# An audio tower on one core: the stages re-ordered from halves of 32 batches to quarters of 16

**Profile.** One profiled execution on the slowest core, in us unless ns is written; L12 is line 12 of the kernel. 1 busy time (PEld: TensorE's weight loads), 2 busy tenths in 40 slices (PEclk: granted clock), 3 DMA queues, 4 the chain that ended last, 5 costly groups with the idle time before them and its releaser, 6 DMA issues.

```text
span 262.8 us, 3913 instructions
## 1 busy us (share of the span) xinstructions
PE 204.8 (78%) x1494; PEld 119.6 (46%) x1494; DVE 154.0 (59%) x338; ACT 106.8 (41%) x144; POOL 94.5 (36%) x99
## 2 busy tenths in 40 slices
PE   8699989769996165998959999755445787949795
PEld 4256546557783012454747777422021244634262
DVE  1068782579487899671877057442563856183824
ACT  2002128945361334658418926752102343124150
POOL 1003363354943855858900600254421960000000
PEclk9799999968999755599988999975555597968799
DMA  4799900000000000000000000000000000000011
GB/s 139 231 247 317 338 21 0 0 4 1 2 0 2 0 1 0 2 0 1 2 0 0 2 2 0 0 2 0 0 0 0 2 0 1 2 0 0 0 44 40
DMA packets 7170, 9.24 MB, mean 35 GB/s; under 512 B 1904, under 2 KB 6384, under 8 KB 7024
## 3 DMA queue, kind: packets, MB, share of 16 engines
q1 hardware_dynamic: 6320, 7.81, 9.9%
q10 hardware_dynamic: 832, 1.19, 1.7%
HBM read 8.47 MB, written 0.52 MB: 34 GB/s over the span
## 4 chain that ended last, share of the span: by engine, by line
PE 49%; DVE 20%; ACT 10%; issue 10%; POOL 6%; DMA 3%; SPq 0%; DVEq 0%; POOLq 0%
PE ps_P L1273 8%; PE ps_P L1242 8%; PE ps_B L1134 4%; PE ps_P L1285 4%; ACT q_sb L540 4%; PE ps_B L1378 3%; PE ps_B L1147 3%; DMA x_sb<-x 3%; PE ps_P L1202 3%; PE ps_P L1342 2%; PE ps_P L1354 2%; PE ps_B L1220 2%; DVE sq_sb L956 2%; DVE row_stat L974 2%; DVE row_stat L959 2%
## 5 line engine op out<-in xcount | busy, mean ns | idle before, releaser
L1273 PE MATMUL ps_P<-prod,x_sb 64*128 64x512 f32 x64 | 27.9, 970 | 23.6 <-DVE prod L968 23.2
L540 ACT ACTIVATE q_sb<-ps_P 128x1024 f32<-128x1024 f32 x32 | 32.4, 1024 | 29.6 <-PE ps_P L1273 15.6
L425 POOL TENSOR_TENSOR sq_sb<-sq_sb,row_stat 128x512 f32<-128x512 f32 x16 | 16.8, 1048 | 55.3 <-DVE row_stat L959 55.3
L1242 PE MATMUL ps_P<-q_sb,rot_sb 128*128 128x256 f32 x128 | 32.1, 402 | 0.4 <-ACT q_sb L540 0.4
L616 ACT ACTIVATE sq_sb<-sq_sb 128x512 f32<-128x512 f32 x16 | 10.1, 630 | 42.2 <-POOL sq_sb L428 42.2
L1242 PEld LDWEIGHTS ps_P<-q_sb,rot_sb 128*128 128x128 f32 x128 | 25.1, 204 | 4.4 <-issue 1.1
L447 POOL TENSOR_TENSOR sq_sb<-q_sb 128x512 f32<-128x512 f32 x16 | 17.2, 1106 | 25.9 <-PE ps_B L1220 21.8
L540 ACT ACTIVATE qr_sb<-ps_P 128x1024 f32<-128x1024 f32 x16 | 16.4, 1024 | 19.1 <-PE ps_P L1242 19.1
L1273 PEld LDWEIGHTS ps_P<-prod,x_sb 64*128 64x128 f32 x64 | 7.4, 276 | 34.3 <-DVE prod L968 30.1
L1202 PE MATMUL ps_P<-xs,wqT 128*128 128x512 f32 x64 | 19.2, 439 | 2.9 <-DVE xs L917 1.5
L1057 DVE TENSOR_TENSOR rot_sb<-ps_P,rot_sb 128x1024 f32<-128x1024 f32 x6 | 7.3, 1223 | 20.1 <-PE ps_P L1354 20.1
(11 more groups left out here) (155 smaller groups left out, 351.4 us busy)
## 6 DMA issues: line engine op xcount, KB each, us to landing
x_sb<-x SPq DMA_DIRECT2D x4, 512.0 KB, 8.1
x_sb<-x SPq DMA_DIRECT2D x2, 1024.0 KB, 11.6
rot_sb<-rot SPq DMA_DIRECT2D x1, 2048.0 KB, 12.9
cst<-const ACTq DMA_DIRECT2D x1, 565.0 KB, 3.6
qr_sb<-wq_t ACTq DMA_DIRECT2D x2, 256.0 KB, 7.2
woT<-wo_t SPq DMA_DIRECT2D x2, 256.0 KB, 11.2
qr_sb<-w_t SPq DMA_DIRECT2D x2, 128.0 KB, 7.0
out<-prod SPq DMA_DIRECT2D x1, 256.0 KB, 2.6
```

The lines of the kernel that those rows point to most:

```text
L425: link(nc.gpsimd.tensor_tensor(r, r, row_stat[:, n % PROB_RING, 0, :].unsqueeze(2).to_broadcast([P, H, W]), ALU.subtract))
L540: return nc.scalar.activation(o, i, ACT.Copy)
L1242: i = mm(o[:, 256 * t:256 * t + 256], rot_sb[:, 4 * k + t, :], q_sb[:, :, 4 * k + t, :, :].rearrange("p c a b -> p a c b"), start=True, st ...
L1273: i = mm(o[:, 512 * s:512 * s + 512], values_sb[r, hf, T, :], probT[r, n % 2, :], start=True, stop=True)
```

**Starting point.**

| | before |
|---|---|
| time, median of three | 266.36 us |
| time of the profiled execution | 264.58 us |
| its span | 262.8 us |
| PE (TensorE) busy | 204.8 us, 78% |
| DVE (VectorE) busy | 154.0 us, 59% |
| ACT (ScalarE) busy | 106.8 us, 41% |
| POOL (GpSimd) busy | 94.5 us, 36% |
| mean granted TensorE clock | 0.83 |
| chain of waits, shares | PE 49%, DVE 20%, ACT 10%, issue 10%, POOL 6%, DMA 3% |
| in an attention tile: row maximum (L959) | 0.69 us |
| second pass of GpSimd (L428) | 1.05 us |
| reciprocal of the sums (L975) | 0.25 us |
| transpose to keys (L968) | 0.65 us |

**Task.**

```python
# pooling: windows of 8 time steps, softmax of a learned score within each window
scores  = einsum('bwkf,of->bwko', xp, w) + b
h       = sum(xp * softmax(scores, axis=2), axis=2)          # 64 batches x 32 tokens x 64
# attention: 16 query heads, one key/value head, causal over 32 tokens
x1      = layernorm(h)
q, k, v = x1 @ wq.T, (x1 @ wkv.T)[..., :64], (x1 @ wkv.T)[..., 64:]
q, k    = rmsnorm(rope(q), q_norm_w), rmsnorm(rope(k), k_norm_w)
h       = h + softmax(mask(q @ k.T / 8)) @ v @ wo.T
# experts: 8, the two best of each token, weights renormalised
x2      = layernorm(h)
comb    = top2(softmax(x2 @ router_w.T))
h       = h + x2 + sum_e comb[:, e] * (gelu(x2 @ w1[e] + b1[e]) @ w2[e] + b2[e])
```

**Modification.** The work is done in four quarters of 16 batches, four tiles each. While quarter q is attended, quarter q+1 is turned, projected and rotated (`xT`, `kv`, `A`, `D`, `KT`, `ss`), quarter q-1 goes through output projection, second layer norm and router, and quarter q-2 through the end of its experts. Each engine's order is written out slot by slot, one slot for each tile, and the three large PSUM regions are split: P0 for scores, P1 and P2 in turn for the rest. VectorE and GpSimd take one tile through all its steps before the next. Key and rotated-query buffers are doubled by quarter, the pooling of the second half of `x` moves into the attention of the first quarter, each rotation job has eight matmuls of 128 columns instead of four of 256, and the top-2 gates are computed with an exponential in place of a tanh. The query squares of all eight head pairs are kept until one job sums them, and the sums are copied by ScalarE.

```diff
-NT = RB * W // P
+Q = 4
+NT = 4
-QB = RB // 2
+QB = B // Q
-SEG = [(0, NT), (NT, NT // 2), (NT + NT // 2, NT // 2)]
-GPSIMD_SUMS = [(2,), (1, 2, 3)]
+GPSIMD_SUMS = [(2,), (1, 3)]
@@ pe_order: TensorE
+    for q in range(Q):
+        n, r, f, g = NT * q, q + 1, q - 1, q - 2
+        add("P0", "S", n)
+        if r < Q:
+            add1("xT", r)
...
+        if n:
+            add2("PV", n - 1)
+        if g >= 0:
+            add2("cb", g, 0)
+            add2("cb", g, 1)
+        if f >= 0:
+            add2("OP", f)
+        if g >= 0:
+            add1("L2", g)
+        add("P0", "S", n + 1)
...
+            add1("kv", r)
+            add2("A", r, 0)
...
+        add2("PV", n)
+        if r < Q:
+            for i in range(1, 4):
+                add2("A", r, i)
...
+        add("P0", "S", n + 2)
+        if f >= 0:
+            add1("x2T", f)
+        if r < Q:
+            add2("D", r, 0)
...
@@ GpSimd
-                for T in range(NT + 1):
-                    if T < NT:
-                        scale(hf, T)
-                    if T >= 1:
-                        normalise(hf, T - 1)
+            for q in range(Q):
+                n, r = NT * q, q + 1
+                scale(n)
...
+                normalise(n)
+                scale(n + 1)
...
+                if r < Q:
+                    rope(r)
+                normalise(n + 1)
+                scale(n + 2)
+                if r < Q:
+                    squares(r, 0)
+                    squares(r, 2)
+                normalise(n + 2)
+                if r < Q:
+                    squares(r, 4)
+                    squares(r, 6)
...
@@ ScalarE
+                if r < Q:
+                    kv_out(r)
+                    q_out(r, 0)
+                attended_out(n)
+                if r < Q:
+                    q_out(r, 1)
+                exp_out(n + 1)
+                if r < Q:
+                    q_out(r, 2)
+                    q_out(r, 3)
+                if f >= 0:
+                    xs2_hi(f)
+                if r < Q:
+                    q_square(r, 1)
+                    q_square(r, 3)
+                    qr_out(r, 0)
...
+                attended_out(n + 1)
+                if r < Q:
+                    q_square(r, 5)
+                    q_square(r, 7)
+                exp_out(n + 2)
...
@@ VectorE
-                for T in range(NT + 2):
-                    if T < NT:
-                        by_query(hf, T)
-                    if 1 <= T <= NT:
-                        sums(hf, T - 1)
-                    if T >= 2:
-                        by_key(hf, T - 2)
+                by_query(n)
+                if q:
+                    query_scales(q)
+                if r < Q:
+                    xs_lo(r)
...
+                if q == 0:
+                    pool_sum(1, 0)
+                sums(n)
...
+                by_key(n)
+                by_query(n + 1)
+                if f >= 0:
+                    ln2(f)
...
+                sums(n + 1)
+                if g >= 0:
+                    finish(g)
+                by_key(n + 1)
...
+                by_query(n + 2)
+                if f >= 0:
+                    xs2_lo(f)
+                if r < Q:
+                    keys(r)
...
+                by_key(n + 2)
+                by_query(n + 3)
+                if f >= 0:
+                    top2(f)
+                sums(n + 3)
+                by_key(n + 3)
+                if r + 1 < Q:
+                    ln1(r + 1)
@@ TensorE, rotation
-                for t in range(4):
-                    i = mm(o[:, 256 * t:256 * t + 256], rot_sb[:, 4 * k + t, :],
+                for t in range(8):
+                    i = mm(o[:, P * t:P * t + P], rot_sb[:, 8 * k + t, :],
```

More of the change, by code:

```diff
@@ L99, in pe_order @@
     jobs = []
+    turn3, turn2, turn1 = [0], [0], [0]
     def add(region, *key):
         jobs.append((key, region))
[L104 to L117, removed]
-        for T in range(NT + 2):
[L119 to L179, removed]
-        if q == 0:
[L181 to L227, removed]
+    def add3(*key):
+        add(("P0", "P1", "P2")[turn3[0] % 3], *key)
+        turn3[0] += 1
@@ new lines, in add2, with add1 @@
+    def add2(*key):
+        add(("P1", "P2")[turn2[0] % 2], *key)
+        turn2[0] += 1
+    def add1(*key):
+        add(("B5", "B4")[turn1[0] % 2], *key)
+        turn1[0] += 1
+    add1("score", 0)
+    add3("wb", 0, 0)
+    add3("wb", 0, 1)
+    add1("hT", 0)
+    add3("wb", 0, 2)
+    add1("xT", 0)
+    add3("wb", 0, 3)
+    add3("A", 0, 0)
+    add1("hT", 1)
+    add3("A", 0, 1)
+    add3("A", 0, 2)
+    add1("kv", 0)
+    add3("A", 0, 3)
+    add1("score", 1)
+    for k in range(3):
+        add3("D", 0, k)
@@ new lines, in pe_order @@
+    add1("ss", 0)
+    add3("D", 0, 3)
+    add1("KT", 0)
+    add1("ssT", 0)
+    for q in range(Q):
[3 more added lines that the diff above has]
+            add1("xT", r)
+        if q == 0:
+            add2("wb", 1, 0)
+        if n:
[9 more added lines that the diff above has]
+        if f >= 0:
+            add1("yT", f)
+        if g >= 0:
+            add1("zT", g)
+        if r < Q:
+            add1("kv", r)
+            add2("A", r, 0)
+        if q == 0:
+            add2("wb", 1, 1)
+        add2("PV", n)
+        if r < Q:
+            for i in range(1, 4):
+                add2("A", r, i)
+        if q == 0:
+            add2("wb", 1, 2)
+        add("P0", "S", n + 2)
[3 more added lines that the diff above has]
+            add2("D", r, 0)
+        if q == 0:
+            add1("hT", 2)
+            add2("wb", 1, 3)
+        add2("PV", n + 1)
+        if r < Q:
+            add2("D", r, 1)
+        if f >= 0:
+            add1("lg", f)
+        if r < Q:
+            add2("D", r, 2)
+            add1("KT", r)
+        add("P0", "S", n + 3)
+        if r < Q:
+            add2("D", r, 3)
+            add1("ss", r)
+        add2("PV", n + 2)
+        if q == 0:
+            add1("hT", 3)
+        if r < Q:
+            add1("ssT", r)
+        if f >= 0:
+            add2("L1", f, 0)
+            add2("L1", f, 1)
+            add1("cT", f)
@@ L228, in pe_order @@
+    add("P0", "PV", NTILES - 1)
+    add2("cb", 2, 0)
+    add2("cb", 2, 1)
+    add("P0", "OP", 3)
+    add1("L2", 2)
+    add1("yT", 3)
+    add1("zT", 2)
+    add1("x2T", 3)
+    add1("lg", 3)
+    add2("L1", 3, 0)
+    add2("L1", 3, 1)
+    add1("cT", 3)
+    add("P0", "cb", 3, 0)
+    add2("cb", 3, 1)
+    add1("L2", 3)
+    add1("zT", 3)
     return jobs
@@ L370, in flat_rows, with square, square_slot_free @@
         def flat_rows(n):
[L372 to L382, removed]
+            return sq_sb[:, n % PROB_RING, :]
+        def square(q, p):
+            if p < 4:
+                return sq_sb[:, 4 + p, :]
+            if q == 0:
+                return sq_sb[:, p - 4, :]
+            o = (4096 if q == 1 else 6144) + TOK * (p - 4)
+            return after_x[:, o:o + TOK]
+        def square_slot_free(eng, q, p):
+            if q:
+                wait_filled(eng, "ss", q - 1)
+            if q == 1 and p >= 4:
+                wait_freed(eng, "wb", 1, 1)
+            if q == 2 and p >= 4:
+                wait_freed(eng, "wb", 1, 3)
         @block.sync
@@ L456, in link, with scale, normalise, squares @@
                 pool.wait_ge(S["pool_link"], steps[0])
-            def rope(hf):
-                wait_freed(pool, "kv", 2 * hf)
-                wait_freed(pool, "kv", 2 * hf + 1)
+            def scale(n):
+                pool.wait_ge(S["row_max"], n + 1)
+                r = tile_rows(n)
+                link(nc.gpsimd.tensor_tensor(r, r, row_stat[:, n % PROB_RING, 0, :].unsqueeze(2).to_broadcast([P, H, W]),
+                                             ALU.subtract))
+                pool.wait_ge(S["scales"], n // NT + 1)
+                nc.gpsimd.tensor_tensor(r, r, rq[:, n, :].unsqueeze(2).to_broadcast([P, H, W]),
+                                        ALU.mult).then_inc(S["logits_ready"], 1)
+            def normalise(n):
+                pool.wait_ge(S["prob_sums"], n + 1)
+                r = tile_rows(n)
+                nc.gpsimd.tensor_tensor(r, r, row_stat[:, n % PROB_RING, 2, :].unsqueeze(2).to_broadcast([P, H, W]),
+                                        ALU.mult).then_inc(S["prob_ready"], 1)
+            def squares(q, p):
+                wait_freed(pool, "A", q, p // 2)
+                square_slot_free(pool, q, p)
+                nc.gpsimd.tensor_tensor(time_major(square(q, p)), q_sb[:, q % 2, :, p, :], q_sb[:, q % 2, :, p, :],
+                                        ALU.mult).then_inc(S["q_squared_p"], 1)
+            def rope(q):
+                wait_freed(pool, "kv", q)
+                if q:
+                    pool.wait_ge(S["kn_ready"], q)
                 mul = nc.gpsimd.tensor_tensor
@@ L475, in lo_part, with expert_weights @@
                     .then_inc(S["weights_ready"], 1)
+            def expert_weights():
+                pool.wait_ge(s_w1, 32)
```

(213 more changed lines are left out.)

675 lines of the change are left out of this document (221 added, 454 removed).

**After the run.** The kernel now needs 7.0% more time.

The changed kernel took 282.8 us, the median of four runs (281.8 to 283.46), beside 265.46 us for the kernel before (264.0 to 269.09): a ratio of 1.0698, with a 95% interval of 1.0661 to 1.0735. The ratio is taken from fast runs alone; the two medians give 1.065. It is slower by 7%. The profiled execution took 283.46 us and its span is 281.7 us.

A forecast was written before the change was run, and what follows sets the result against it. Order, not any single engine, was taken to bound the kernel. 58 us to the first score tile, 150 of attention and 30 of tail make 238, plus about 2 outside the span: 240 us, 8 times in 10 within 224 to 262.

The forecast's parts named there:

- the allowance for the other jobs inside a serial tile: Attention: interleaved layer norm, pool sums, key norms, copies and squares add 2.1 us a tile, making 9.4 us, 150 us in all.
- The first tile: Start of the kernel: attention starts after one quarter's projection, first score tile near 58 us instead of near 80.
- A serial tile with nothing else in it: Attention: one tile's steps on VectorE and GpSimd with eight handovers take 7.3 us, sixteen make a floor of 117 us.
- The tail: After the last attention tile: one segment of output projection and experts remains instead of two, 30 us instead of 41.8.
- TensorE's work fits: Attention slots: TensorE's work fits, since its 103 us between 81 and 221 us included half-clock matmuls.
- The other side: Attention: every interleaved job delays the serial chain, 11.5 us a tile, 184 us, kernel 274 us; slower was given 0.13.

**Why the prediction was wrong.**

The forecast was 240 us and the kernel took 282.8 us, slower than before and not faster. The step that failed is the allowance for the other jobs inside a serial tile: 2.1 us a tile was allowed, and they took 4.5.

The main cause of the loss is the stage from the first to the last attention tile, which grew by 51.5 us (134.6 to 186.1) against 32.6 us saved around it. Two things meet there, a tile that runs alone and more of VectorE's work, and the runs size them:

- Serial tiles. With only VectorE's and GpSimd's order changed to one tile at a time, the kernel before went from 263.7 to 302.3 us, and its stage from 134.6 to 171.7 us, with VectorE's idle time up from 52.5 to 90.2 us. That is 37.1 us of the stage. A tile with no other job in it then took 7.1 us, 3.0 us of VectorE's work and 4.1 us of its waits for GpSimd and ScalarE.
- VectorE's work in the stage. It is 132.3 us in the changed kernel, against 81.5 us in the kernel before with serial tiles, 50.8 us more. By the windows, 36.4 us of these took the place of idle time (53.8 us instead of 90.2), and the other 14.4 us made the stage longer (171.7 to 186.1). VectorE's waits for the exponential and for GpSimd's last pass fell from 66.7 to 31.6 us. That this work is on the path was shown by leaving some of it out in the changed kernel: 15.7 us less of VectorE's work in the stage made the stage 11.4 us shorter. The whole kernel took 264.2 us, 18.6 less, but 5.8 us of that are behind the last tile, where mostly the granted clock differed (0.89 against 0.68).

The split is an accounting of windows. The serial order was run by itself only in the kernel before. Putting a second tile under way in the changed kernel gave 330 us (the orders of VectorE, GpSimd and ScalarE alone), 295 us (with the scores early in TensorE's order too) and 289 us (with the other jobs put in the waits). So it isn't shown that the changed kernel can have those 37 us back. What would hold up three tiles in it stays open.

Point by point, with the forecast of 240 us:

- The first tile was forecast near 58 us into the span. It came at 57.6 us. Right.
- A serial tile with nothing else in it was forecast at 7.3 us, 117 us for sixteen. It took 7.1 us in the kernel before with serial tiles. Right.
- "I allow 2.1 us a tile" for the other jobs between the steps. This is the step that failed. A tile took 11.6 us, 4.5 us over the bare tile, and the stage 186.1 us instead of 150. VectorE's work in the stage is 8.3 us a tile (132.3 / 16), of which a tile's own steps are 3.0 and the other jobs 5.2. So 4.5 of these 5.2 us came on top of the bare tile. The jobs did fill half of the waits inside the tiles (66.7 to 31.6 us), but 22.2 us of other idle time came with them, 13.5 of it for scores. The allowance was set without adding up what VectorE had to do. Its busy time in the stage was readable in part before the change: 84.8 us from 81 to 221 us (29.22 + 28.64 + 26.94). To it come the pooling of the second half, layer norms and router work that had stood outside, and 27.5 us that didn't exist. Of those 27.5 us most came from short operations that are now issued once for each quarter: by summed durations, the inverse roots took 35.8 us in 128 instructions instead of 21.3 us in 88, and the router with its top two 20.2 us in 88 instead of 11.3 in 57. The greater number is only part of it. Of the inverse roots' 35.8 us, 13.1 are time above the shortest instruction of the same line and shape, against 4.9 of 21.3 before; the rows further down show where that comes from.
- The tail was forecast at 30 us, since it "keeps one segment instead of two". It took 38.0 us. The third quarter's end of the experts was still behind the last tile: its gate broadcasts (`cb`, 2.07 us) and `L2` (1.90 us) stand behind the last `PV` in TensorE's order. And the output projection of the last quarter took 4.77 us, against 3.68 us for that of the second quarter, which ran at the full granted clock; the mean granted clock behind the last tile was 0.68.
- "TensorE's work fits": it does. TensorE was busy 133.8 us of the stage's 186.1. It cost time through its order: scores behind output projection and experts. Moving them ahead brought the kernel to 274.6 us, 8.2 us less, 5.1 of them in the stage; once some of VectorE's work was left out, it took 262.1 instead of 264.2 us, on another chip.
- The other side was stated as every job delaying the serial chain, 11.5 us a tile and 274 us. That is nearly what happened: 11.6 us a tile, and the 8 us of tail on top. The prediction named it and gave "slower" 0.13. The serial tile had been priced, but as a floor with cheap jobs, where the jobs should have been laid into its 4.1 us of waits one by one.

The VectorE rows have one more thing in them. When a quarter's key norm ran beside GpSimd's squares, two operations on four elements in each partition took 0.96 us each, where the next took 0.16:

```profile
133.83 1.08 POOL L423 TENSOR_TENSOR sq_sb<-sq_sb,rq 128x512 f32<-128x512 f32 x1
...
134.03 0.90 DVE L803 TENSOR_SCALAR stat<-stat 128x4 int32<-128x4 int32 x1
134.87 2.03 POOL L437 TENSOR_TENSOR sq_sb<-q_sb 128x512 f32<-128x512 f32 x2
...
134.96 0.96 DVE L804 TENSOR_TENSOR stat<-stat 128x4 f32<-128x4 f32 x1
135.96 0.96 DVE L805 TENSOR_TENSOR stat<-stat 128x4 f32<-128x4 f32 x1
136.95 0.16 DVE L806 SCALAR_TENSOR_TENSOR stat<-stat 128x4 f32<-128x4 f32 x1
```

The second one ends at 136.92, as the GpSimd pair ends (134.87 + 2.03 = 136.90). Summed over the kernel, VectorE instructions exceed the shortest of their own line and shape by 23.9 us, against 13.2 us in the kernel before. Nearly all of it, 22.8 and 12.3 us, is in instructions that overlap one of GpSimd. So by an estimate from these sums some 10 of the 27.5 us are lengthening beside GpSimd, and not more work. No run took it away, so its share of the time is argued and not shown. The Trainium skill, page "SBUF — State Buffer", section "SBUF: two separate sides", says that the two engines share a pair of ports as an exclusive lock: when a VectorE instruction has two inputs in SBUF and GpSimd's reads SBUF, or when VectorE's is in a mode that uses both of its port pairs, the one that starts first holds the shared pair for its whole instruction and the other is blocked. The two rows of 0.96 us have two such inputs, and agree with it. The row of 0.90 us has one, and it too ends (134.93) as the GpSimd pass before ends (133.83 + 1.08 = 134.91); the trace doesn't show its mode.

**What to carry to other kernels.**

A software pipeline over stages takes away the stages' ends, but whatever engine serves every stage then has all its work in one place. Add up that engine's busy time in the new steady stretch, before the waits are looked at, and count fixed-price short operations once for each new chunk. Keep as many tiles under way as before, or price what it costs: in the kernel before, the order of VectorE's three calls and GpSimd's two was worth 38 us. When an in-order schedule is loosened at one engine, look at what the others' orders hold back; the three attempts at a second tile took 330, 295 and 289 us, with the waits moved to other places.

**What was not expected of the hardware.**

- Four-element VectorE operations of 0.16 us took 0.96 us when a GpSimd operation of 1.03 us ran beside them. That is six times their length.
- The time behind the last tile went with the granted clock: 38.0 us at 0.68 in the changed kernel, and 34.8 us at 0.79 when only scores had been moved ahead, with the same jobs there, and 32.2 us at 0.89 with 1.9 us of VectorE's work left out. TensorE was busy 27.1, 23.5 and 21.7 us. The clocks are means over stretches at the two levels, 1.2 and 2.4 GHz; the product with the values took 2.08 us at the lower level and 1.13 us at the higher.
- Making VectorE less idle at one wait lengthened others by nearly as much. In the form with the jobs in the waits, 15.2 us less waiting for GpSimd came with 18.7 us more for scores, and idle time was 53.8 us in both.
